# Three of five layer normalisations: row sums from the residual additions, sums of squares on ScalarE

**Profiler page.** The page is one execution under the profiler, slowest core; times in us unless marked ns, Lnnn a source line. Parts: engine busy times, 40 slices in busy tenths (PEclk is TensorE's granted clock), DMA queues, the critical chain, the costliest instruction groups (busy, mean ns, idle before and its releaser), DMA issues. The chain is left out here.

```text
span 1292.1 us, 38876 instructions
## 1 busy us (share of the span) xinstructions
PE 1201.7 (93%) x13695; PEld 851.3 (66%) x13695; DVE 1163.0 (90%) x3854; ACT 995.7 (77%) x2001; POOL 852.3 (66%) x1134
## 2 busy tenths in 40 slices
PE   7897798999999999999999999999999999989887
PEld 6675576667676766667676767666676766656554
DVE  4589999999999999999999999999999999998544
ACT  3644587879797979889797979889797978766764
POOL 1424497959586877968696877959596866856310
PEclk9888999999999999999999999999999999999989
DMA  7621121202021221212121211212121111110111
GB/s 202 178 65 35 28 67 43 59 23 67 23 76 35 55 56 27 63 33 69 31 59 43 68 50 37 65 26 60 29 73 35 44 50 27 35 26 10 26 43 42
DMA packets 111391, 67.25 MB, mean 52 GB/s; under 512 B 13837, under 2 KB 107871, under 8 KB 111199
## 3 DMA queue, kind: packets, MB, share of 16 engines
q1 hardware_dynamic: 109166, 63.71, 18.4%
q10 hardware_dynamic: 2032, 1.05, 0.4%
HBM read 22.33 MB, written 4.19 MB: 21 GB/s over the span
## 5 line engine op out<-in xcount | busy, mean ns | idle before, releaser
L1225 ACT ACTIVATE prob<-turned_score 128x1024 f32<-128x1024 f32 x320 | 326.3, 1020 | 95.6 <-PE turned_score L897 93.4
L1484 POOL TENSOR_TENSOR pair<-full,pair 128x512 f16<-128x512 f32 x182 | 211.3, 1166 | 131.7 <-ACT pair L1190 126.9
L1490 POOL TENSOR_SCALAR far<-far 128x512 bf16<-128x512 bf16 x256 | 158.6, 620 | 83.3 <-DVE far L1400 64.0
L1386 DVE MATCH_REPLACE8 rest<-top,score 128x256 f32<-128x256 f32 x512 | 210.2, 422 | 0.0
L1400 DVE MATCH_REPLACE8 far<-best,rest 128x256 bf16<-128x256 f32 x512 | 207.9, 419 | 0.2 <-issue 0.2
L1383 DVE MAX8 top<-score 128x8 f32<-128x256 f32 x512 | 194.8, 426 | 6.2 <-PE score L897 5.9
L1373 DVE TENSOR_REDUCE rowmax_l<-score 128x4 f32<-128x1024 f32 x121 | 147.7, 1221 | 33.0 <-PE score L897 22.3
L897 PE MATMUL work<-pair_n,w_m_hi 128*128 128x256 f16 x1024 | 173.1, 273 | 1.4 <-ACT pair_n L1190 1.3
L897 PE MATMUL work<-pair_n,w_m_lo 128*128 128x256 f16 x512 | 139.6, 273 | 0.0
L1190 ACT ACTIVATE pair<-full 128x512 f16<-128x512 f32 x192 | 121.2, 631 | 18.7 <-DMA q_stack_l<-pair 1.4
L1469 POOL TENSOR_SCALAR rstd_n<-mean_var_n 128x2 f32<-128x2 f32 x64 | 14.3, 223 | 147.5 <-DVE mean_var_n L1356 144.4
(11 more groups left out here) (206 smaller groups left out, 3178.1 us busy)
## 6 DMA issues: line engine op xcount, KB each, us to landing
k_stack_t<-pair SPq DMA_DIRECT2D x96, 64.0 KB, 2.3
k_stack_l<-pair SPq DMA_DIRECT2D x96, 64.0 KB, 2.3
q_stack_w<-pair SPq DMA_DIRECT2D x93, 64.0 KB, 2.3
k_stack_w<-pair SPq DMA_DIRECT2D x93, 64.0 KB, 2.3
q_stack_t<-pair SPq DMA_DIRECT2D x93, 64.0 KB, 2.3
q_stack_l<-pair SPq DMA_DIRECT2D x93, 64.0 KB, 2.3
ctx_l<-in_ctx SPq DMA_DIRECT2D x16, 256.0 KB, 2.8
ctx_t<-in_ctx_turned SPq DMA_DIRECT2D x16, 256.0 KB, 2.8
```

The source lines that it names most:

```text
L1225: act.activation(prob[:, at:at + 2, :], both_b[:, :, :], ACT.Exp).then_inc(exp_done, 1)
L1386: m = dve.match_replace(rest[p % 2][:, t, :], eight[:, t, :], bank[:, t * L:(t + 1) * L], -FAR)
L1484: pool.tensor_tensor(pr[:, 1, :, :], whole[:, :, :], pr[:, 0, :, :], ALU.subtract).then_inc(split_lo, 1)
L1490: pool.tensor_scalar(tile, tile, FAR, -1.0, ALU.add, ALU.mult).then_inc(far_fixed, 1)
```

**Old kernel.**

| | before |
|---|---|
| device time of the profiled execution | 1293.89 us |
| its span in the trace | 1292.1 us |
| PE (TensorE matmul) busy | 1201.7 us, 93% |
| DVE (VectorE) busy | 1163.0 us, 90% |
| ACT (ScalarE) busy | 995.7 us, 77% |
| POOL (GpSimd) busy | 852.3 us, 66% |
| PEclk, the granted TensorE clock as a share of full speed, mean | 0.98 |

**Computes.**

```python
# block L0 (eps 1e-6); m = silu(mod) @ w_ada + b_ada, split into nine shifts, scales, gates
h = _ln(x) * (1 + sc_msa) + sh_msa                      # n1
h = _self_attn(h, w_qkv, b_qkv, w_so, b_so)             # windows of 128, rolled by 64
x = x + h * g_msa                                       # xa_w
h = _ln(x) * (1 + sc_mca) + sh_mca                      # n2
h = _topk_cross_attn(h, context, ...)                   # softmax over the 16 best of 256 scores
x = x + h * g_mca                                       # xa_t
h = _ln(x) * (1 + sc_mlp) + sh_mlp                      # n3
h = _swiglu(h, w_m1, b_m1, w_m2, b_m2)
x = x + h * g_mlp                                       # xa_m
# block L1 (eps 1e-5), the context as x_kv
xq = _ada_ln(x_q, t_vec, Wss_q, bss_q)                  # n4
xkv = _ada_ln(x_kv, t_vec, Wss_kv, bss_kv)              # nc
return x_q + (softmax(q k / 4) v @ Wp + bp)             # xa_l
```

**Patch.** For n2, n3 and n4 the stage `bn` on VectorE is left out. The addition to x that comes before is done in two instructions of 256 columns instead of one of 512, which also write the sum of each row. GpSimd makes the negative mean of it (new stage `ms`), ScalarE squares x plus the negative mean and sums the squares of each row (new stage `sq`; the squares go to the next tile of the ring `full` and are read by nobody), and GpSimd's `rs` takes the variance from that sum. n1 and nc stay with bn_stats. All five lists of `ORDERS` come in another order: VectorE's loses 48 stages `bn`, ScalarE's gains 48 `sq`, GpSimd's 48 `ms`, and TensorE's and SyncE's keep their stages. `IDLE_WORK` has 518 idle matmuls in place of 503, at partly other stages, still nearly all of the first three and the last three items.

```diff
+        SUMMED = ("n2", "n3", "n4")
+        row_sum = {s: sb(f"row_sum_{s}", [P, LT], F32) for s in SUMMED}
+        square_sum = {s: sb(f"square_sum_{s}", [P, LT], F32) for s in SUMMED}
...
-            [k for k in plan["act"] if k[0][:2] in ("sp", "fo") and k[0] != "sp_cx"])}
+            [k for k in plan["act"] if k[0][:2] in ("sp", "fo", "sq") and k[0] != "sp_cx"])}
...
+            if kind == "sq":
+                return full_done, full_no[key]
...
+                elif kind == "sq":
+                    act.wait_ge(mean_done[s], b + 1)
+                    n = full_no[piece, b, 0] - 1
+                    if n >= NFULL:
+                        act.wait_ge(*full_freed(full_keys[n - NFULL]))
+                    squares = full_tile(piece, b)
+                    for t in range(LT):
+                        m = act.activation(squares[:, t, :], X[b % NX][:, t, :], ACT.Square, bias=rstd[s][:, 2, t:t + 1],
+                                           accum_out=square_sum[s][:, t:t + 1])
+                    m.then_inc(full_done, 1)
...
-                    else:
-                        dve.wait_ge(x_added[of_x(s)], b + 1)
...
-                    x = X[b % NX]
-                    dve.tensor_tensor(x[:, :, :], x[:, :, :],
-                                      d_bank(src, b, 0)[:, :].rearrange("p (t c) -> p t c", t=LT),
-                                      ALU.add).then_inc(x_added[s], 1)
+                    x, bank = X[b % NX], d_bank(src, b, 0)
+                    if s == "l":
+                        dve.tensor_tensor(x[:, :, :], x[:, :, :], bank[:, :].rearrange("p (t c) -> p t c", t=LT),
+                                          ALU.add).then_inc(x_added[s], 1)
+                        continue
+                    if b > 0:
+                        dve.wait_ge(mean_done[AFTER[s]], b)
+                    for t in range(LT):
+                        m = dve.scalar_tensor_tensor(x[:, t, :], x[:, t, :], 1.0, bank[:, t * C:(t + 1) * C], ALU.mult, ALU.add,
+                                                     accum_out=row_sum[AFTER[s]][:, t:t + 1])
+                    m.then_inc(x_added[s], 1)
...
+                if kind == "ms":
+                    pool.wait_ge(x_added[ADDED[s]], b + 1)
+                    pool.tensor_scalar(rstd[s][:, 2, :], row_sum[s][:, :], -1.0 / C, 0.0, ALU.mult,
+                                       ALU.add).then_inc(mean_done[s], 1)
+                elif kind == "rs":
                     n = rs_no[piece, b, 0] - 1
-                    pool.wait_ge(stat_done[s], b + 1)
+                    if s in SUMMED:
+                        pool.wait_ge(full_done, full_no["sq_" + s, b, 0])
+                    else:
+                        pool.wait_ge(stat_done[s], b + 1)
...
+                    if s in SUMMED:
+                        pool.tensor_scalar(rstd[s][:, 0, :], square_sum[s][:, :], 1.0 / C, eps, ALU.mult,
+                                           ALU.add).then_inc(pool_own, 1)
+                    else:
+                        pool.tensor_scalar(rstd[s][:, 0, :], mv[s][:, :, 1], eps, 1.0, ALU.add, ALU.mult).then_inc(pool_own, 1)
+                        pool.tensor_scalar(rstd[s][:, 2, :], mv[s][:, :, 0], -1.0, 0.0, ALU.mult, ALU.add)
```

More of the change, by code:

```diff
@@ L58 @@
     "pe": (
[129 rows of a table removed]
-    "act": (
[96 rows of a table removed]
-    "dve": (
[74 rows of a table removed]
-    "pool": (
[84 rows of a table removed]
-}
-IDLE_WORK = ("pj_wq:0:0=60 a_w:0:0=18 gd_w:0:0=17 gd_w:0:2=17 bk_w:0:0=17 xt_w:0:0=12 x4_n2:0:0=18 pj_tq:0:0=38 "
-             "a_w:1:0=5 a_w:1:2=14 a_t:0:0=14 a_t:0:1=19 gd_w:1:3=25 pr_w:1:0=44 gd_t:0:2=57 pj_tq:1:0=7 "
-             "gd_t:0:3=16 a_t:1:0=12 xt_w:2:0=23 b_l:15:0=11 b_l:15:5=13 bk_l:15:0=13 pr_l:15:0=33")
[129 rows of a table added]
+    "act": (
[100 rows of a table added]
+    "dve": (
[70 rows of a table added]
+    "pool": (
[88 rows of a table added]
+}
+IDLE_WORK = ("pj_wq:0:0=59 a_w:0:0=6 gd_w:0:0=22 gd_w:0:1=19 gd_w:0:2=11 bk_w:0:0=17 x4_n2:0:0=25 pj_tq:0:0=38 "
+             "a_w:1:0=13 a_t:0:0=20 b_w:1:0=28 o_w:1:0=8 a_t:0:2=9 a_t:0:5=61 x4_n2:1:0=14 b_t:0:4=16 a_t:1:0=11 "
+             "pr_w:2:0=12 x4_n4:14:0=5 o_l:13:2=12 ot_l:13:0=10 bk_l:13:0=8 m2:15:2=11 x4_n4:15:0=5 pj_lq:15:0=19 "
+             "a_l:15:7=12 bk_l:15:0=14 pr_l:15:0=33")
 def idle_work():
@@ L558, in build @@
         LN = ("n1", "n2", "n3", "n4", "nc")
-        stats = {s: sb(f"stats_{s}", [P, LT, 6], F32) for s in LN}
-        mv = {s: sb(f"mean_var_{s}", [P, LT, 2], F32) for s in LN}
+        SUMMED = ("n2", "n3", "n4")
+        stats = {s: sb(f"stats_{s}", [P, LT, 6], F32) for s in LN if s not in SUMMED}
+        mv = {s: sb(f"mean_var_{s}", [P, LT, 2], F32) for s in LN if s not in SUMMED}
+        row_sum = {s: sb(f"row_sum_{s}", [P, LT], F32) for s in SUMMED}
+        square_sum = {s: sb(f"square_sum_{s}", [P, LT], F32) for s in SUMMED}
         rstd = {s: sb(f"rstd_{s}", [P, 3, LT], F32) for s in LN}
@@ L660, in build @@
         guard_out = {s: sem(f"guard_out_{s}") for s in "wtl"}
-        stat_done = {s: sem(f"stat_{s}") for s in LN}
+        stat_done = {s: sem(f"stat_{s}") for s in LN if s not in SUMMED}
+        mean_done = {s: sem(f"mean_{s}") for s in SUMMED}
         norm_done = {s: sem(f"norm_{s}") for s in LN}
@@ L752, in heads @@
             return [(z * 8 + 2 * g + hh, hh, z) for hh in range(2) for z in range(2)]
-        def of_x(s):
-            return {"n1": None, "n2": "w", "n3": "t", "n4": "m", "nc": None}[s]
+        AFTER = {"w": "n2", "t": "n3", "m": "n4"}
+        ADDED = {n: s for s, n in AFTER.items()}
         full_keys = list(full_no)
@@ L1298, in _ @@
                 kind, _, s = piece.partition("_")
-                if (piece, b) == ("bn_n2", 0):
+                if (piece, b) == ("xa_w", 0):
                     dve.wait_ge(last_bias_at, 32)
@@ L1345, in _ @@
                         dve.wait_ge(x_in[b % NX], 48 * (b // NX + 1))
-                    elif s == "nc":
+                    else:
                         dve.wait_ge(ctx_in["l"], 16 * (b + 1))
-                    else:
-                        dve.wait_ge(x_added[of_x(s)], b + 1)
                     if b > 0:
@@ L1461, in _ @@
                 kind, _, s = piece.partition("_")
-                if kind == "rs":
+                if kind == "ms":
[3 more added lines that the diff above has]
+                elif kind == "rs":
                     n = rs_no[piece, b, 0] - 1
-                    pool.wait_ge(stat_done[s], b + 1)
+                    if s in SUMMED:
+                        pool.wait_ge(full_done, full_no["sq_" + s, b, 0])
+                    else:
+                        pool.wait_ge(stat_done[s], b + 1)
                     if n >= 2:
@@ L1468, in _ @@
                     src = ctx_tile["l"] if s == "nc" else X[b % NX]
-                    pool.tensor_scalar(rstd[s][:, 0, :], mv[s][:, :, 1], 1e-5 if s in ("n4", "nc") else 1e-6, 1.0,
-                                       ALU.add, ALU.mult).then_inc(pool_own, 1)
-                    pool.tensor_scalar(rstd[s][:, 2, :], mv[s][:, :, 0], -1.0, 0.0, ALU.mult, ALU.add)
+                    eps = 1e-5 if s in ("n4", "nc") else 1e-6
+                    if s in SUMMED:
+                        pool.tensor_scalar(rstd[s][:, 0, :], square_sum[s][:, :], 1.0 / C, eps, ALU.mult,
+                                           ALU.add).then_inc(pool_own, 1)
+                    else:
+                        pool.tensor_scalar(rstd[s][:, 0, :], mv[s][:, :, 1], eps, 1.0, ALU.add, ALU.mult).then_inc(pool_own, 1)
+                        pool.tensor_scalar(rstd[s][:, 2, :], mv[s][:, :, 0], -1.0, 0.0, ALU.mult, ALU.add)
                     pool.wait_ge(pool_own, 2 * n + 1)
```

**After the run.** The edit saved 0.92% of the run time.

The kernel after takes 1281.26 us (median of 6 runs, 1278.3 to 1282.9), against 1294.15 us before on the same chip; the ratio is 0.9908, with a 95% interval of 0.9885 to 0.9931. The gain is 12.9 us, 0.9%. The profiled execution took 1281.51 us, its span is 1279.6 us.

What follows compares the result with a forecast made beforehand. TensorE (587.2 of 600 us busy) and VectorE (582.1) were taken as close to full. VectorE alone pacing would gain 44 us, a rigid TensorE allows about 20; a little over half of VectorE's gain, 24 us, gives 1271 us, range 1250 to 1292.

Steps and rivals of the forecast that it cites:

- What VectorE would save: VectorE: 50.9 us of statistics out, 7.3 us of longer additions in, net gain about 43.6 us, 2.7 us an item.
- a row sum that costs little on top: VectorE's additions to x: writing each row's sum was expected to cost little beyond the 7.3 us of longer additions.
- How much of it would come through: Steady part: a little over half of VectorE's gain, 24 us, since some of TensorE's busy time can shrink with earlier inputs.
- The bound that the forecast itself had worked out for a rigid TensorE: Steady part: if TensorE's busy time were rigid, only its idle 12.8 us in 600 could go, about 20 us overall.
- ScalarE has room: ScalarE: 96 squares add 54 us, 85% to about 89% busy; its 93.4 us of waits for TensorE leave room.
- A longer path that costs only at the ends: Addition to normalised rows, now across VectorE, GpSimd, ScalarE and GpSimd: costs a little, only for first and last items.
- a slower kernel of 1306 us: ScalarE: squares, in order and sharing three tiles with copies, hold up exponentials and TensorE waits: 1306 us; slower had chance 0.12.

**Why the prediction came out right in sign and high in size.**

The forecast was 1271 us, a gain of 24 us; the kernel took 1281.26 us, a gain of 12.9 us, faster as forecast and within the range of 1250 to 1292. The time of an item is taken below from item 3 to item 12, between GpSimd's first products of the SwiGLU block; busy time of an item is the busy share of 300 to 900 us times it.

**The main cause.** Two engines were nearly full in the steady part, TensorE at 97.9% and VectorE at 97.0%, and the change relieved VectorE alone. TensorE's busy time of an item stayed what it was, 70.93 us before and 70.73 after, so the item could only go from 72.47 us towards that: it reached 71.94. VectorE gave up 1.80 us an item, and 0.53 us of it came out as time (0.18 to 0.45 us by the item's other three products). That VectorE no longer paces there is shown by the kernel after with VectorE relieved of another 1.1 us an item (no row sums, and the bn_stats that are left read 32 columns): an item took 71.97 us, no shorter at all, and the kernel 1278.9 us. These nine items hold 4.8 us of the 12.5 us between the two profiled spans; 6.7 us came later.

**What VectorE would save: right in its two parts together, too high as a whole.** The forecast was 43.6 us: statistics of 50.9 us out, 7.3 us of longer additions in, and a row sum that costs little on top. With overlapping time counted once, the statistics gave 46.6 us, as bn_stats and bn_aggr run partly over each other, and the additions cost 3.6 us more, 43.0 us net. The row sum was as cheap as forecast: an addition took 417 ns, as a plain two-operand instruction of 256 columns (420 ns), and its read of the accumulator of 83 ns ran beside the next addition. The Trainium skill, page "VectorE: DVE Perf Modes", section "Two Vector instructions with no wait between them", says that an op that also writes out its accumulator is two instructions, the main one and an accumulator read; the trace agrees, with 96 DVE_READ_ACCUMULATOR beside 96 additions. Yet VectorE's busy time as a whole fell by only 35.0 us. Of the 105.9 us of statistics and additions before, 17.8 us lay under other instructions of VectorE, and of the 62.9 us after 8.7 us: to take out time that lies under other work saves nothing. The forecast had added up groups as if they stood one behind the other.

**How much of it would come through: the step that failed.** The forecast took a little over half of VectorE's saving, on the view that some of TensorE's busy time, whose ends are modelled, would shrink when its inputs come earlier. It did not: 70.93 and 70.73 us an item in the kernels before and after, 70.7 in the kernel without squares, 70.8 with still less VectorE work, 70.7 with the old sums in the new lists, 71.2 with the new sums in the old lists. It fell only where matmuls were taken out (67.9 us). The bound that the forecast itself had worked out for a rigid TensorE, about 20 us from its idle time, was the one to start from, and not all of that idle time went: 1.54 us an item before, 1.21 after.

**That TensorE is not the whole limit either** is shown by leaving out 32 of an item's matmuls: 2.85 us of busy time less gave 0.88 us an item after (1274.0 us), and 3.02 us less gave 0.27 us before (1288.3 us). With less TensorE work its waits for VectorE's row maxima and top-k steps grew from 1.3 to 11.6 us of 600 in the kernel after. In the steady part the relief of one is worth more where the other has been relieved: 0.53 us for VectorE alone, 0.27 for TensorE alone, 1.41 for both. The medians of the whole kernel do not show it as clearly: 12.9 us, 6.1 us and 20.4 us. The Trainium skill, page "Perfetto Trace Analysis", section "Identifying the Most-Contended Engine", warns that matmul busy time is not a good measure of how close TensorE is to its roofline. In these runs it was a good sign of what relief of VectorE would not bring, and a poor one of what relief of TensorE brings.

**ScalarE has room: right.** The forecast was 54 us of squares at no cost. They took 47.7 us and 18.6 us of accumulator reads, partly overlapped, 39.8 us of busy time more in all; replaced by one tiny instruction each, the kernel took 1280.6 us, the same.

**A longer path that costs only at the ends: wrong at the end and in the middle.** The sums now go from VectorE to GpSimd, ScalarE and GpSimd again. At the last item, where nothing hides it, the path from addition to variance took 2.27 us against 1.79, a little more, as forecast. But the end as a whole did not lose; from item 12's SwiGLU product to the end the kernel gained 6.7 us. And in the middle the path is not hidden in every order of the stages. The new sums in the old lists of stages took 1343.3 us, 75.14 us an item. There ScalarE stands at squares until the mean is there, and TensorE waits 12.2 us of 600 for exponentials, against 1.8 in the kernel after: about half of what its idle time grew. That is the mechanism by which the forecast had a slower kernel of 1306 us. The new lists with the old sums took 1312.3 us. So neither half makes the gain alone: old sums 1294.4 us in the old lists and 1312.3 in the new, new sums 1343.3 and 1281.3. The forecast had priced the work and put no price on the order.

**Still open:** which stages of the end gave the 6.7 us. At 0.53 us an item the last three and a half items would account for about 1.9 us of it, an estimate. With the old sums in the new lists that stretch took 261.6 us, between the 263.7 of before and the 257.0 of after, so lists and move both seem to have a part; the idle work was not tried by itself. Nor were lists made anew for the old sums tried, so how much of the 12.9 us better lists alone could have given is not shown.

**What to carry to other kernels.**

Where two engines are each busy for 97% or more of the steady part, work out the busy time of an item on both. Here TensorE's did not shrink, so the relief of VectorE could give at most what TensorE had idle, 1.5 us an item, and it gave 0.53. Work that is moved from one engine to two others in fixed lists can need lists made for it: here the same instructions gained 12.9 us in one order and lost 48 us in another. To learn whether an engine still paces, take more work off it and look at the time of an item; take that time by more than one mark, as here the marks differ by 0.35 us.

**What the runs showed of the hardware that was not expected.**

A sum taken along with an operation was nearly free on VectorE and not quite on ScalarE. The timeline of the kernel after at the last item, where nothing else is in the way (start, length, in us):

```profile
1226.92 0.42 DVE L1471 SCALAR_TENSOR_TENSOR x_tile<-x_tile,work 128x256 f32<-128x256 f32 x1 [3.60 <-PE work L905]
1227.27 0.08 DVE L1471 DVE_READ_ACCUMULATOR x_tile<-x_tile,work 128x1 f32 x1
1227.27 0.42 DVE L1471 SCALAR_TENSOR_TENSOR x_tile<-x_tile,work 128x256 f32<-128x256 f32 x1
1227.61 0.08 DVE L1471 DVE_READ_ACCUMULATOR x_tile<-x_tile,work 128x1 f32 x1
1227.79 0.19 POOL L1490 TENSOR_SCALAR rstd_n<-row_sum_n 128x2 f32<-128x2 f32 x1 [8.27 <-DVE x_tile L1471]
1228.01 0.51 ACT L1209 ACTIVATE full<-x_tile,rstd_n 128x256 f32<-128x256 f32 x1 [0.79 <-POOL rstd_n L1490]
1228.42 0.19 ACT L1209 ACTIVATION_READ_ACCUMULATOR full<-x_tile,rstd_n 128x1 f32 x1
1228.52 0.49 ACT L1209 ACTIVATE full<-x_tile,rstd_n 128x256 f32<-128x256 f32 x1
...
1229.19 0.19 POOL L1504 TENSOR_SCALAR rstd_n<-square_sum_n 128x2 f32<-128x2 f32 x1 [1.21 <-ACT full L1209]
```

The two additions start 0.35 us apart here, and 0.34 us apart in the median of the 48 pairs; VectorE's plain two-operand instructions of 256 columns (`attn`) also start 0.34 us apart where one follows another. So the read of 0.08 us delays nothing. The two squares start 0.51 us apart here and 0.49 us in the median, as long as one square runs. ScalarE's copies of 256 columns out of PSUM with a bias per row, 0.47 us each, start 0.37 us apart: they overlap, and squares with a sum do not. Whether it is the sum that holds up the next square was not tried by itself.

From the start of the addition to GpSimd's work on the variance it takes 2.27 us here. In the kernel before, in the same quiet place, the timeline has the addition at 1240.38 us and GpSimd's first instruction on the variance at 1242.17 us, 1.79 us later: the longer way costs about 0.5 us when every engine is free. Between 300 and 900 us, where they are not, the median over 24 additions went from 3.2 to 4.0 us.
